# Attention and gated FFN block: the second tile's softmax exponentials made per head on ScalarE, straight from PSUM

### What is the reference?

```python
# x: (16, 1024, 256); H = 16 heads, W = 64 tokens a window, D = 16
qkv = einsum('btc,ec->bte', layernorm(x), w_attn)        # split by window, head
att = einsum('bnihd,bnjhd->bnhij', q, k) / sqrt(D)
att = softmax(att, axis=-1)                              # over the 64 keys
y = einsum('bnhij,bnjhd->bnihd', att, v)
x = x + layernorm(einsum('btc,oc->bto', y, w_proj))
# w_gate, w_up: (768, 256); w_down: (256, 768); int32, times 1/127
h = silu(layernorm(x) @ wg.T) * (layernorm(x) @ wu.T)
x = x + layernorm(h @ wd.T)
```

### What was edited?

For the second tile DVE no longer subtracts the maximum from the 1024 scores of each partition. It writes minus the maximum, 128 x 16 values, into a new tile `neg_max`. ACT then makes the exponentials with 16 instructions, one for each head, each reading 128 x 64 scores from PSUM with the head's column of `neg_max` as its bias, and writing `probs`. PE's wait ahead of `hidden` (and, in the first steps, ahead of the scores) is for `exp_done` where it was for DVE's subtraction, since ACT is now the last reader of the banks. The first tile is computed as before.

```diff
+        neg_max = sb("neg_max", [P, HEADS])
...
@@ PE, step
                     elif c.live:
-                        pe.wait_ge(softmax_steps, count(c, 8, 6))
+                        pe.wait_ge(exp_done, count(c, TT, 2))
                     scores(0, 0)
...
                 if c.live:
                     pe.wait_ge(x2T_lo_done, count(c, 1, 1))
                     if b.live:
-                        pe.wait_ge(softmax_steps, count(b, 8, 6))
+                        pe.wait_ge(exp_done, count(b, TT, 2))
                     else:
                         pe.wait_ge(glu_steps, count(e, 2 * HP, 4))
                     hidden(score_ps[:, 0, :], wg_hi, wg_lo, 0, gate_done, low)
...
@@ ACT
+            def exponentials_less_max(g):
+
+                act.wait_ge(softmax_steps, count(g, 8, 6))
+                for h in range(HEADS):
+                    last = act.activation(probs[1][:, h * WIN:(h + 1) * WIN],
+                                          score_ps[:, h // 4, h % 4 * WIN:(h % 4 + 1) * WIN], ACT.Exp,
+                                          bias=neg_max[:, h:h + 1])
+                last.then_inc(exp_done, 1)
...
                 if b.live:
-                    exponentials(b, 1)
+                    exponentials_less_max(b)
...
@@ DVE
+            def negate_maximum(g):
+                dve.wait_ge(softmax_steps, count(g, 8, 5))
+                dve.tensor_scalar(neg_max[:, :], score_max[1][:, :], -1.0, None, ALU.mult).then_inc(softmax_steps, 1)
...
                 if b.live:
-                    less_maximum(b, 1)
+                    negate_maximum(b)
```

### Where does the old version spend its time?

How to read it: one execution, slowest core, us unless ns; L and a number is a source line. 1 busy time by engine, 2 the same in 40 slices (tenths; PEclk the granted TensorE clock), 3 DMA queues, 4 the chain that set the end, 5 groups by cost and what they waited for, 6 DMA issues and landing times.

```text
span 1507.2 us, 46511 instructions
## 1 busy us (share of the span) xinstructions
PE 1340.2 (89%) x17462; PEld 1238.9 (82%) x17462; DVE 1321.6 (88%) x2835; ACT 940.4 (62%) x1621; POOL 820.4 (54%) x905
## 2 busy tenths in 40 slices
PE   5799999999999999999999999999999999999984
PEld 4688888888888888888888888888888888888884
DVE  4588999999999999999999999999999999999883
ACT  5466666666666666666666666666666666666652
POOL 0255565555555556556556556556556556555553
PEclk8799999999999999999999999999999999999997
DMA  3111111111111111111111111011011111111110
GB/s 119 44 44 31 56 56 35 49 56 38 46 56 42 42 56 44 40 56 47 37 56 49 35 56 56 28 56 56 28 56 56 33 50 56 36 47 56 36 30 22
DMA packets 67443, 71.03 MB, mean 47 GB/s; under 512 B 7248, under 2 KB 58960, under 8 KB 67408
## 3 DMA queue, kind: packets, MB, share of 16 engines
q1 hardware_dynamic: 67408, 70.55, 15.4%
HBM read 20.19 MB, written 16.78 MB: 25 GB/s over the span
## 4 chain that ended last, share of the span: by engine, by line
PE 43%; DVE 22%; ACT 18%; issue 13%; POOL 1%; DVEq 1%; DMA 1%; ACTq 0%; SPq 0%; POOLq 0%
PE turn L377 21%; PE score_ps L377 9%; DVE probs L742 5%; PE turn L360 5%; DVE score_max L736 5%; PE pT_ps L418 5%; DVE h_sb L767 4%; ACT ffn_sb L581 4%; ACT probs L592 4%; PE yT_ps L431 3%; DVE prob_sum L749 3%; ACT hT_hi L576 3%; ACT yT_hi L576 2%; ACT v_stage L576 2%; ACT pT L576 2%
## 5 line engine op out<-in xcount | busy, mean ns | idle before, releaser
L298 POOL TENSOR_TENSOR probs<-probs,inv_sum 128x512 f32<-128x512 f32 x256 | 294.3, 1169 | 415.5 <-DVE inv_sum L754 415.5
L304 POOL TENSOR_TENSOR hT_lo<-h_sb,hT_hi 128x512 fp32r<-128x512 f32 x192 | 247.9, 1291 | 74.5 <-ACT hT_hi L576 74.4
L377 PE MATMUL turn<-wd_hi,hT_hi 128*128 128x256 f32 x768 | 188.9, 288 | 5.9 <-POOL hT_lo L304 5.9
L576 ACT ACTIVATE pT<-pT_ps 128x512 f32<-128x512 f32 x256 | 152.1, 594 | 56.5 <-PE pT_ps L418 56.5
L377 PE MATMUL turn<-wd_hi,hT_lo 128*128 128x256 f32 x768 | 183.3, 281 | 0.0
L749 DVE TENSOR_REDUCE prob_sum<-probs 128x16 f32<-128x1024 f32 x128 | 156.2, 1220 | 21.1 <-ACT probs L592 21.1
L576 ACT ACTIVATE hT_hi<-h_sb 128x512 fp32r<-128x512 f32 x192 | 120.7, 629 | 85.6 <-DVE h_sb L767 85.4
L418 PE MATMUL pT_ps<-ident,probs 128*128 128x128 f32 x1024 | 156.3, 275 | 7.5 <-POOL probs L298 6.0
L736 DVE TENSOR_REDUCE score_max<-score_ps 128x16 f32<-128x1024 f32 x128 | 155.3, 1213 | 4.3 <-PE score_ps L404 4.3
L742 DVE TENSOR_TENSOR probs<-score_ps,score_max 128x1024 f32<-128x1024 f32 x128 | 156.0, 1219 | 2.2
L377 PE MATMUL turn<-xT_hi,wa_hi 128*128 128x256 f32 x512 | 154.9, 303 | 2.1 <-DVE xT_lo L704 1.4
(11 more groups left out here) (144 smaller groups left out, 4289.5 us busy)
## 6 DMA issues: line engine op xcount, KB each, us to landing
x_sb<-in_L_attn_x_dram SPq DMA_DIRECT2D x64, 256.0 KB, 2.8
x_res<-x_sb SPq DMA_DIRECT2D x64, 256.0 KB, 2.3
v_sb<-v_stage SPq DMA_DIRECT2D x256, 64.0 KB, 2.0
out_dram<-out_sb SPq DMA_DIRECT2D x64, 256.0 KB, 2.2
wa_raw<-in_L_attn_w_attn_dram SPq DMA_DIRECT2D x1, 768.0 KB, 4.9
wg_int<-in_L_ffn_w_gate_dram SPq DMA_DIRECT2D x1, 768.0 KB, 7.4
wu_int<-in_L_ffn_w_up_dram SPq DMA_DIRECT2D x1, 768.0 KB, 9.2
wd_int<-in_L_ffn_w_down_dram SPq DMA_DIRECT2D x1, 768.0 KB, 10.5
```

What stands on the lines that cost most here:

```text
L298: pool.tensor_tensor(p[:, m], p[:, m], inv[:, m].unsqueeze(3).broadcast_to([P, 4, 2, WIN]), ALU.mult).then_inc(probs_scaled, 1)
L304: pool.tensor_tensor(hT_lo[:, j, :, :], h_sb[:, j, :].rearrange("p (b t) -> p b t", b=2), hT_hi[:, j, :, :].bitcast(f32), ALU.subtract).th ...
L377: mm = pe.matmul(out_ap, x, y, start=(i == 0 and k == 0), stop=(i == n - 1 and k == len(products) - 1))
L576: act.activation(to, of, ACT.Copy, scale=scale).then_inc(done, 1)
```

### How fast was the old version?

| | before |
|---|---|
| time, median of 3 runs | 1509.38 us (1507.63 to 1512.68) |
| profiled execution's own span | 1507.2 us |
| PE busy | 1340.2 us (89%) |
| DVE busy | 1321.6 us (88%) |
| ACT busy | 940.4 us (62%) |
| POOL busy | 820.4 us (54%) |
| mean granted TensorE clock, share of full speed | 0.986 |
| chain that ended last, by engine | PE 43%, DVE 22%, ACT 18%, issue 13% |

### What happened to the run time?

New time over old: 1.1309, so slower.

| | before | changed |
|---|---|---|
| time, median | 1510.3 us (1507.63 to 1512.68, 4 runs) | 1708.01 us (1707.09 to 1710.3, 4 runs) |
| ratio to before | | 1.1309, 95% interval 1.129 to 1.1328 |
| profiled execution's own span | 1507.2 us | 1705.3 us |
| mean granted TensorE clock | 0.986 | 0.954 |

What follows compares the result with a forecast made beforehand. PE was taken to bound the kernel where the change acts: 16 exponentials of 4.0 us in all start its gate product 2.9 us later, 186 us over 64 steps, giving 1692 us, 1630 to 1765 holding it 8 times in 10.

Steps and rivals of the forecast that it cites:

- ACT starts no earlier: Second tile's exponentials: ACT cannot start before 810.25, behind copy x2T_hi; DVE being done 1.1 us earlier brings nothing.
- Which engine binds there: At the gate product: PE bounds the kernel, starting at 811.44 us without a pause, having waited 2.4 us in the span.
- Length of the exponentials: ACT, second tile: 16 instructions of 64 columns at 0.24 us each, 4.0 us with the last one's end.
- No slack behind: After the exponentials: PE's gate product starts 2.9 us later, little slack takes it up; 64 steps make 186 us.
- DVE's pass gives nothing back: DVE's lost pass, 1.21 us, lay ahead of a wait for ACT's x2T_hi and gives nothing back.
- More than one road: Behind the exponentials: PE's gate product waits for the banks; DVE's sum and ACT's copies kT move by the same amount.

Runs made afterwards that it cites:

- the run in SBUF: Against the kernel before: second tile's exponentials made in place in SBUF by 16 instructions with bias pointers, DVE's subtraction and PE's wait for it kept; 1715.35 us.
- both roads opened: Against the kernel before: 16 exponentials in place in SBUF, PE's early bank release kept, DVE's FFN statistics moved ahead of its sum; 1620.29 us, ratio 1.074.

### Why the prediction came out nearly right

The forecast was 1692 us within 1630 to 1765; the kernel took 1708.01. (The forecast's own 186 us on the recorded 1509.38 give 1695; the difference does not matter here.) The main cause of the measured outcome is that sixteen small ACT instructions take 3.38 us where one large one took 1.06, at a place where nothing takes up a delay. With one instruction of 1024 columns from the same banks, and all else as changed, the kernel took 1519.28 us, and with four 1546.08.

- **ACT starts no earlier.** Forecast: DVE's early end brings ACT nothing, since its copy x2T_hi stands ahead. Held: the exponentials started 0.49 us behind that copy in both traces.
- **Which engine binds there.** Forecast: PE bounds the kernel where the change acts, since it starts the gate product without a pause. That PE had next to no wait there was read rightly (2.4 us in the span). But in the trace of the kernel before, the chain that ended last went through PE's gate product in only about half of the steps. In the others it went from the second tile's exponentials through DVE's sum, as in the step that the prediction read (exponentials from 810.25 us, sum from 811.34). So the exponentials were on the chain already, and neither PE nor DVE had slack for a delay.
- **Length of the exponentials.** Forecast 4.0 us; measured 3.38. This term was mis-sized. One instruction of 64 columns lasted 373 ns, inside the 0.28 to 0.42 that was forecast. But neighbours started 0.2 us apart ((3.38 - 0.37) / 15), so they overlapped by 0.17 us and not by 0.1. In place in SBUF the same 16 lasted 336 ns each and 3.92 us together, 0.24 us apart, which was the figure assumed. The Trainium skill ("ScalarE: Activation LUTs", "What ACT_TABLE_LOAD costs") gives 186 ns and 0.833 ns a column, 93 ns more for each pointer operand, and an overlap of about 93 ns. By that page, as an estimate, 64 columns with a bias pointer last 0.33 us and start 0.24 us apart; the run in SBUF agrees with its 0.336 and 0.24, the changed kernel, which reads PSUM, does not with its 0.373 and 0.20.
- **No slack behind.** Forecast: PE's start moves by 2.9 us and all of it reaches the end. The start moved by 2.25 us against that of the exponentials, and the step became 2.4 us longer wherever the clock stayed full. With PE's wait filled by unused matmuls every step was that long and the kernel took 1663.93 us, 152 us over before. Held, with the smaller size.
- **DVE's pass gives nothing back.** Forecast: its 1.21 us lay ahead of a wait for x2T_hi. Held: that wait grew from 24.9 to 96.0 us in the span, and the kernel with one instruction, which lacks the pass too, was slower than before by 0.5%.
- **The lower clock was not foreseen.** The prediction had no term for it. PE idled 2.1 us ahead of the gate product in each step, and in 29 of 63 steps the granted clock fell to 0.50 (1.2 GHz) soon after, for some 3.4 us in the step read. Filling the idle time with unused matmuls brought 44 us back. So 152 us of delay and about 44 us of clock make the 198, where 186 us of delay alone had been forecast; an exponential term too long and a clock term left out nearly cancel, so that the number came this close is partly luck.
- **More than one road.** The prediction told the mechanism as PE's wait for the banks, with DVE's sum moving alongside. The runs show that opening either road alone is not enough. With the banks released as early as before and only the exponentials split (3.92 us long there), the kernel still took 1715.35 us. With DVE's statistics moved ahead of its sum and PE's wait left, it took 1704.31. With both roads opened it took 1620.29. Of these 88 us below the changed kernel about half is the clock, which no longer falls: at full clock a step took 24.8 us in the changed kernel and 24.15 with both roads opened. Against the split alone, 1.21 of the 2.06 us gained in the steps compared were on the road through DVE and 0.81 the clock; about 1.0 of the 1.21 goes with one small instruction of the statistics (128 x 2 values), which took 1.07 us behind the sum in most steps and 0.17 ahead of it; in two full-clock steps where it took 0.17 behind the sum too, the step was 1.0 us shorter. The larger part of the delay, 110 us over before, stays with both roads opened; by which way was not tested.

Left open: the kernel with one exponential instruction is 8 us slower than before, 0.13 us a step. Its instruction lasts 1.114 us instead of 1.058, and 0.05 us of a step's 0.13 arise behind the copy x2T_hi, where it stands. The other 0.07 to 0.08 arise ahead of that copy: PE's 24 down products there take 2.82 us from first to last start in the step read, where two successive steps before had them in 2.70 and 2.79. Why is not settled.

### What carries over to other kernels?

Splitting one ACT instruction by head so that it can carry a per-partition bias costs 0.15 us for each further piece here (0.19 in place in SBUF); count that before counting what another engine saves, and look first whether the saving engine only waits for something else afterwards. When a late result has two consumers, check both: opening one road alone gained 4 us at most here, and both together 88. Read the chain of the kernel before over several steps, too: it shows whether the instruction that becomes longer is on it already, and by which road. An engine that gets a new wait in every step can lose more than the wait: if it is TensorE, look at the granted clock in the stretch behind it, and not at the mean.

### What did the runs show of the hardware that was not expected?

- The granted clock can fall after matmuls have resumed: PE idled from about 939.7 to 941.8 us, ran about 1.4 us at full clock, and only then went to half, until about 946.7. The same idle time a step earlier, 914.9 to 917.0, had no such sequel: 24.79 us against 26.28 for two steps alike in work. What decides between the two was not tested.
- Useless matmuls made the kernel faster: 992 more of them, 44 us less.
- Small exponentials with a bias pointer start 0.2 us apart when they read PSUM and 0.24 us apart when they work in place in SBUF, although each one's own duration is longer from PSUM (373 against 336 ns).
- A DVE instruction on 128 x 2 values lasted 1.07 us in most groups and 0.17 us in others of the same run. In the step read it started at 771.59 us and ended at 772.66, and two scaling passes of POOL that ran beside it ended at 772.64. With the statistics ahead of the sum it lasted 0.17 us in all 64 groups. Whether POOL's passes are the cause was not tested.
